# Dealing the v projection out between the qk units and the scores of a windowed attention

### What is the reference?

```python
# x: 2 x 512 x 512; three sublayers, each x = x + f(layernorm(x)); this is the second, local attention
# 16 heads of 32, windows of 256 rows with a stride of 128, so two windows over the first 384 rows of a batch
qkv = (x @ w_qkv + b_qkv)            # q, k, v: 512 columns each
scores = q_window @ k_window.T / sqrt(32)
probs = softmax(scores)
o = (probs @ v_window) @ w_out + b_out
# before it: a cross-attention style embedding; after it: a mixture of 8 experts, top 2
```

### What was edited?

The v matmuls are numbered through, 72 in all, and dealt to the 16 groups: 3 and 5 by turns, and what is left (13) to the last. A group's slot on TensorE is now scores, one unit (while there are any left, the unit two ahead of the group), its share of v. All v tiles go to bank 7, one after another; the units and the first transposed maximum take turns in the three other banks. VectorE evicts a finished v tile behind the maximum of the group in whose slot it ends. The first shifted scores stand ahead of the wait for the last v tile.

```diff
+        MAX_TURN = 2 * DC + 2
+        V_PRODUCTS = 3 * DC
+        V_IN_SLOT = [(3, 5)[n % 2] for n in range(B * NWIN * DC - 1)]
+        V_IN_SLOT.append(V_PRODUCTS * B * AT - sum(V_IN_SLOT))
...
+        def v_tiles_after(n):
+
+            return sum(V_IN_SLOT[:n]) // V_PRODUCTS, sum(V_IN_SLOT[:n + 1]) // V_PRODUCTS
...
 (VectorE)
-            for b in range(B):
-                for n in range(6):
-                    maxima(NWIN * DC * b + n)
-                    if b == 0 and n < DC:
-                        dve.wait_ge(w_out_hi_ready, n + 1)
-                        dve.tensor_tensor(w_out_lo[:, n, :], w_out_sb[:, n, :], w_out_hi[n][:].bitcast(F32),
-                                          ALU.subtract).then_inc(w_out_lo_ready, 1)
-                keep_v(b, 0)
-                maxima(NWIN * DC * b + 6)
-                keep_v(b, 1)
-                maxima(NWIN * DC * b + 7)
-                keep_v(b, 2)
+            for n in range(B * NWIN * DC):
+                maxima(n)
+                if n < DC:
+                    dve.wait_ge(w_out_hi_ready, n + 1)
+                    dve.tensor_tensor(w_out_lo[:, n, :], w_out_sb[:, n, :], w_out_hi[n][:].bitcast(F32),
+                                      ALU.subtract).then_inc(w_out_lo_ready, 1)
+                for m in range(*v_tiles_after(n)):
+                    keep_v(m)
...
 (TensorE)
+            def project_v(first, end):
+
+                for i in range(first, end):
+                    m, (k, n) = i // V_PRODUCTS, divmod(i % V_PRODUCTS, 3)
+                    if i % V_PRODUCTS == 0 and m > 0:
+                        pe.wait_ge(v_ready, m)
+                    w, xt = part_pairs[n]
+                    last = pe.matmul(banks[7], xt[:, k, m * P:(m + 1) * P], w[:, k, 2 * D:3 * D],
+                                     start=(i % V_PRODUCTS == 0), stop=(i % V_PRODUCTS == V_PRODUCTS - 1))
+                    if i % V_PRODUCTS == V_PRODUCTS - 1:
+                        last.then_inc(v_summed, 1)
...
-            for b in range(B):
-                for u in range(2 * DC):
-                    project_qk(b, u)
-                    if b == 1 and u == 0:
-                        turn_max(0)
-                    if u >= 2:
-                        scores(NWIN * DC * b + u - 2)
-                project_v(b, 0)
-                scores(NWIN * DC * b + 6)
-                project_v(b, 1)
-                scores(NWIN * DC * b + 7)
-                project_v(b, 2)
+            for u in range(2):
+                project_qk(0, u)
+            for n in range(B * NWIN * DC):
+                scores(n)
+                if n + 2 == MAX_TURN:
+                    turn_max(0)
+                if n + 2 < B * 2 * DC:
+                    project_qk(*divmod(n + 2, 2 * DC))
+                project_v(sum(V_IN_SLOT[:n]), sum(V_IN_SLOT[:n + 1]))
             pe.wait_ge(slot_ones_ready, 1)
+            shifted_scores(0)
             pe.wait_ge(v_ready, B * AT)
-            shifted_scores(0)
             turn_max(1)
```

More of the change, by code:

```diff
@@ L347, in then, with max_bank @@
                 self.join()
+        MAX_TURN = 2 * DC + 2
+        V_PRODUCTS = 3 * DC
+        V_IN_SLOT = [(3, 5)[n % 2] for n in range(B * NWIN * DC - 1)]
+        V_IN_SLOT.append(V_PRODUCTS * B * AT - sum(V_IN_SLOT))
         def unit_bank(b, u):
-            return (0, 1, 6)[((2 * DC + AT) * b + u) % 3]
+            unit = 2 * DC * b + u
+            return (0, 1, 6)[(unit + (unit >= MAX_TURN)) % 3]
+        def v_tiles_after(n):
+            return sum(V_IN_SLOT[:n]) // V_PRODUCTS, sum(V_IN_SLOT[:n + 1]) // V_PRODUCTS
+        def max_bank(b):
+            return 7 if b == B - 1 else (0, 1, 6)[MAX_TURN % 3]
         def group_of(n):
@@ L705, in keep_max @@
                 act.wait_ge(max_turned, b + 1)
-                act.activation(maxT[:, b, :], banks[7][:, 0:WIN], ACT.Copy).then_inc(maxT_ready, 1)
+                act.activation(maxT[:, b, :], banks[max_bank(b)][:, 0:WIN], ACT.Copy).then_inc(maxT_ready, 1)
             for u in range(2 * DC):
@@ L714, in _ @@
             for u in range(2 * DC):
+                if 2 * DC + u == MAX_TURN:
+                    keep_max(0)
                 keep_qk(1, u)
-                if u == 0:
-                    keep_max(0)
             def exponents(n):
@@ L999, in _, with keep_v @@
             dve.wait_ge(cols_loaded, 48)
-            def keep_v(b, i):
-                m = b * AT + i
+            def keep_v(m):
                 dve.wait_ge(v_summed, m + 1)
-                dve.tensor_tensor(v_sb[:, m, :], banks[unit_bank(b, 2 * DC + i)], b_v_row[:], ALU.add).then_inc(v_ready, 1)
+                dve.tensor_tensor(v_sb[:, m, :], banks[7], b_v_row[:], ALU.add).then_inc(v_ready, 1)
             def maxima(n):
@@ L1368, in _, with free_rotation @@
             part_pairs = ((wq_hi, xnT_hi), (wq_hi, xnT_lo), (wq_lo, xnT_hi))
[L1369 to L1377, removed]
+            def free_rotation(item):
+                if item - 3 == MAX_TURN:
+                    pe.wait_ge(maxT_ready, 1)
+                elif item >= 3:
+                    before_it = item - 3
+                    pe.wait_ge(qk_ready, before_it + 1 - (before_it > MAX_TURN))
             def project_qk(b, u):
@@ L1382, in project_qk @@
                 c = is_k * DC + g
-                free_unit_bank(b, u)
+                unit = 2 * DC * b + u
+                free_rotation(unit + (unit >= MAX_TURN))
                 for k in range(DC):
@@ L1417, in turn_max @@
                 pe.wait_ge(max_ready, NWIN * DC * (b + 1))
-                if b > 0:
-                    pe.wait_ge(maxT_ready, b)
+                if b == 0:
+                    free_rotation(MAX_TURN)
                 for q in range(2):
-                    last = pe.transpose(banks[7][:, q * P:(q + 1) * P],
+                    last = pe.transpose(banks[max_bank(b)][:, q * P:(q + 1) * P],
                                         max_row[:, b, q].rearrange("p h s x -> p (h s x)"), ident[:])
```

### Where does the old version spend its time?

The page is one execution under the profiler, slowest core; times in us unless marked ns, Lnnn a source line. Parts: engine busy times, 40 slices in busy tenths (PEclk is TensorE's granted clock), DMA queues, the critical chain, the costliest instruction groups (busy, mean ns, idle before and its releaser), DMA issues.

```text
span 574.1 us, 10644 instructions
## 1 busy us (share of the span) xinstructions
PE 464.8 (81%) x3130; PEld 363.7 (63%) x3131; DVE 342.2 (60%) x512; ACT 210.0 (37%) x252; POOL 154.2 (27%) x177
## 2 busy tenths in 40 slices
PE   0786896999998999994289999999999999997100
PEld 0563555878765555873168888888888887785100
DVE  3939767684784777887766776662566637431010
ACT  0766553211115555433055444541444525221110
POOL 1538045000001222000212444353343433322321
PEclk9798988999999999995589999999999999998755
DMA  8950002000000000476267898985479867853645
GB/s 276 393 216 1 1 0 115 33 2 1 1 1 1 2 2 2 174 248 202 74 239 231 230 311 264 303 279 160 106 235 315 278 176 219 260 132 107 156 67 164
DMA packets 34500, 85.77 MB, mean 149 GB/s; under 512 B 4928, under 2 KB 4928, under 8 KB 34432
## 3 DMA queue, kind: packets, MB, share of 16 engines
q1 hardware_dynamic: 26608, 71.11, 35.1%
q0 software_dynamic: 5152, 12.06, 10.7%
q10 hardware_dynamic: 2704, 2.12, 1.4%
HBM read 74.54 MB, written 12.85 MB: 152 GB/s over the span
## 4 chain that ended last, share of the span: by engine, by line
PE 65%; DVE 15%; ACT 8%; DMA 5%; issue 4%; POOL 0%; POOLq 0%; PEldq 0%; SPq 0%; DVEq 0%; ACTq 0%
PE bank L1584 19%; PE head_banks L1610 18%; ACT probsT L724 5%; DVE neg_max L1011 4%; PE head_banks L1411 3%; PE head_banks L1437 3%; PE bank L1397 3%; PE head_banks L1629 3%; PE bank L1386 3%; PE bank L1306 2%; PE bank L1508 2%; DMA x_res<-in_x_dram 2%; DMA x_gath<-x_rows,gather_at 2%; DMA sum_rows<-y_sb,add_at 2%; PE head_banks L1558 2%
## 5 line engine op out<-in xcount | busy, mean ns | idle before, releaser
L1036 DVE TENSOR_TENSOR w_lo<-w_raw,w_hi 128x2048 f32 (+1 forms) x32 | 72.5, 2289 | 15.6 <-ACT w_hi L735 15.6
L1584 PE MATMUL bank<-w_hi,xT_hi 128*128 (+1 forms) x152 | 61.8, 407 | 4.1 <-issue 2.6
L1610 PE MATMUL head_banks<-w_hi,hT_hi 128*128 x152 | 61.7, 406 | 3.8 <-DVE hT_lo L1198 3.8
L767 ACT ACTIVATE y_sb<-y_sb,score_col 128x512 f32<-128x512 f32 x23 | 16.6, 723 | 129.8 <-DVE y_sb L1209 129.8
L735 ACT ACTIVATE w_hi<-w_raw 128x2048 f32 (+1 forms) x32 | 60.5, 1912 | 6.8 <-DMA w_raw<-in_L_ffn_W_dram 3.9
L1610 PE MATMUL head_banks<-w_hi,hT_lo 128*128 x152 | 60.1, 396 | 0.0
L1584 PE MATMUL bank<-w_lo,xT_hi 128*128 (+1 forms) x152 | 60.0, 395 | 0.0
L1610 PE MATMUL head_banks<-w_lo,hT_hi 128*128 x152 | 59.8, 393 | 0.0
L1209 DVE TENSOR_TENSOR y_sb<-head_banks,b_row 128x512 f32<-128x512 f32 x23 | 15.9, 692 | 59.5 <-PE head_banks L1610 40.8
L1011 DVE TENSOR_REDUCE neg_max<-head_banks 128x8 f32<-128x2048 f32 x16 | 36.7, 2292 | 20.1 <-PE head_banks L1411 20.1
L1584 PE MATMUL bank<-w_hi,xT_lo 128*128 (+1 forms) x152 | 47.4, 393 | 0.0
(11 more groups left out here) (265 smaller groups left out, 977.5 us busy)
## 6 DMA issues: line engine op xcount, KB each, us to landing
w_raw<-in_L_ffn_W_dram SPq DMA_DIRECT2D x34, 1024.0 KB, 5.8
b_row<-in_L_ffn_b_dram SPq DMA_DIRECT2D x23, 512.0 KB, 5.2
b_row<-in_L_ffn_b_dram SPq DMA_DIRECT2D x23, 256.0 KB, 4.3
ctx_sb<-in_ctx_dram SPq DMA_DIRECT2D x2, 2048.0 KB, 19.2
wq_raw<-in_L_attn_w_qkv_dram SPq DMA_DIRECT2D x4, 768.0 KB, 18.3
sum_rows<-x_res SPq DMA_DIRECT2D x9, 256.0 KB, 4.6
x_res<-in_x_dram SPq DMA_DIRECT2D x2, 1024.0 KB, 9.1
x_rows<-x SPq DMA_DIRECT2D x8, 256.0 KB, 3.0
```

What stands on the lines that cost most here:

```text
L1036: dve.tensor_tensor(w_lo[:, bass.ds(base + q * QCOLS, QCOLS)], w_raw[:, q % 2, :], w_hi[:, bass.ds(base + q * QCOLS, QCOLS)].bitcast(F32), ...
L1584: last = pe.matmul(banks[a], x_part[:, k, :], w[:, bass.ds(s + k * H + a * 512, 512)], start=(k == 0 and x_part is xT_hi and w is w_hi), s ...
L1610: last = pe.matmul(banks[4], h_part[:, k, :], w[:, bass.ds(s + DC * H + k * D, D)], start=(k == 0 and h_part is hT_hi and w is w_hi), stop ...
```

### How long did it take before?

| what | value |
| --- | --- |
| median of 3 runs | 575.4 us (574.63 to 576.08) |
| profiled execution | 575.85 us, span of its trace 574.1 us |
| granted TensorE clock, mean of the span | 0.923 |
| TensorE, VectorE, ScalarE busy, whole span | 464.8, 342.2, 210.0 us |
| stage from 96.0 to 172.2 us: TensorE, VectorE, ScalarE busy | 73.26, 50.49, 12.93 us |
| the same stage: granted clock | 0.98 |
| the same stage: TensorE's scores (L1411) waiting for the maxima (L1011) | 2.0 us in 10 waits, the longest 0.3 us |

### What did the forecast say?

The prediction took slots with a unit and three or five v matmuls as bound by TensorE. It summed 8.7 us of added waits less 2.9 us removed to 5.8 us more, predicting 581.0 us, range 578.6 to 583.0.

### Faster or slower?

The kernel now needs 1.6% more time.

The changed kernel takes 584.39 us (median of 4 runs, 584.13 to 584.92) against 575.33 us before on the same chip: 9.06 us more, ratio 1.0159 (95% interval 1.0141 to 1.0176). The prediction had the direction and not the size: 581.0 us, range 578.6 to 583.0.

A forecast was written before the change was run, and what follows sets the result against it.

The forecast's parts named there:

- The stretch: First qk unit to first shifted scores: 8.7 us added less 2.9 us removed, 5.8 us, nothing behind absorbing it.
- The stalls: TensorE waits added in groups 3, 9, 14, 15 and at the first scores, mostly for v evictions: 8.7 us.
- the short slot of group 14: Group 14 has only three v matmuls under its maximum, so TensorE waits 1.7 us.
- the first scores: They follow unit 1 directly and wait for its eviction (0.58 us) and hand-over: 0.7 us.
- 2.62 + 0.69 us: VectorE: operation after the maximum starts 2.62 us after the maximum's start; the v eviction takes 0.69 us.
- The gain: 2.0 us of waits on the maxima and 0.83 us before the shifted scores removed: at most about 2.9 us.
- The last tile: Group 15: after a wait of about 3.3 us a whole v tile of 2.95 us follows.
- Passed on as it is: Behind the stretch: nothing absorbs the 5.8 us, and the exponents start later by that much.

### Why was the prediction right in direction and wrong in size?

**The main cause.** The change made the six v tiles share one bank, with tiles that end one matmul into a group's slot. The next tile's first matmul then waits for the eviction of the tile before it, and VectorE takes that eviction behind the maximum of the same group. TensorE stood still for 5.4 us in three places (1.5, 0.9 and 3.0 us), and the tile behind the longest wait ran mostly at 1.2 GHz and took 4.76 us instead of 2.93 us. Dealing the matmuls 3, 5, 4, so that tiles end with a slot, took these waits and the low clock away: the stretch from the first qk unit to the first shifted scores fell from 82.78 to 74.79 us (76.09 us before the change), and the whole kernel took 0.9966 (0.9934 to 0.9998) of the time of the kernel before the change. The stretch carries 6.7 of the 9.06 us that the change cost; the rest came behind it.

The Trainium skill, PSUM — Partial Sum Buffer, "Summary: rules for kernel authors", says for reading sums while a matmul runs: "Target a different bank". The trace agrees: the qk units, which take turns in three banks, had no wait for a bank, and the v tiles in their one bank waited 5.4 us.

**The stalls, right in place, a little too large.** The prediction named groups 3, 9 and 15 (of 0 to 15), in whose slots a tile ends after one matmul, the short slot of group 14 and the first scores: 1.8, 1.2, 3.3, 1.7 and 0.7 us, 8.7 in all. The recorded waits are 1.5, 0.9, 3.0, 1.6 and 0.7 us. A recorded wait begins at the modelled end of the matmul ahead of it, so the loss is better read from start to start. In group 15:

```profile
169.77 0.50 PE L1406 MATMUL bank<-wq_lo,xnT_hi 128*128 128x512 f32 x1
173.26 0.79 PE L1406 MATMUL bank<-wq_hi,xnT_hi 128*128 128x512 f32 x1 [2.99 <-DVE v_sb L1017]
```

These two start 3.49 us apart, those around the waits of groups 3 and 9 1.90 and 1.30 us, where a v matmul follows another after 0.23 us (after 0.34 us right behind scores). That makes 1.7, 1.1 and 3.15 us, 5.9 in all, and 8.2 us with group 14 and the first scores. The eviction ended when it was expected: in group 15 at 173.22 us, 3.3 us after the start of the maximum at 169.90 us, as 2.62 + 0.69 us had it.

**The gain, a little too small.** The prediction let the change remove at most 2.9 us, the waits on the maxima and the gap before the shifted scores. The ten short waits and the gap are gone from the list of waits. But the added terms are 8.2 us and 1.8 us for the last tile, 10.0 us, and the stretch grew by 6.7 us, so 3.3 us were removed. With the matmuls dealt 3, 5, 4 it comes out alike: that kernel waits 1.4 + 0.7 = 2.1 us and its stretch is still 1.3 us shorter than before, so 3.4 us were removed. The part beyond 2.9 us was not traced to single rows.

**The last tile, a term put at nothing.** It was put at 2.95 us, its time at full clock, although it was to stand behind 3.3 us of idle time. It took 4.76 us, 1.8 us more. The profile before the change had shown such a fall: behind 3.1 us of idle time ahead of the first unit, three units (36 matmuls) took 8.08 us at a mean granted clock of 0.79, where the 12 matmuls of one unit took 2.11 us later.

```profile
96.07 8.08 PE bank L1386 x36
```

The Trainium skill, TensorE: Matmul & The Clock Gate, "What's actually happening", puts it as "the default state is throttled, and activity releases the throttle". The trace agrees: the granted clock was 0.50 after the wait and 0.94 at the tile's end. But the wait of 3.0 us was not what brought the fall here: the clock fell at 170.2 us, and the wait began at 170.27 us. With the wait filled by 12 matmuls whose sums nobody reads the clock fell all the same, behind 1.6 us of idle time in group 14; with that idle time filled by 6 such matmuls instead, the wait alone sufficed, and the tile took 4.59 us.

**The stretch, near by luck in part.** Forecast were 8.7 - 2.9 = 5.8 us, measured 8.2 + 1.8 - 3.3 = 6.7 us. The stalls too large by 0.5 us and the gain too small by 0.4 us hid half of the 1.8 us that the clock cost. (575.4 + 5.8 us make 581.2 us, where the forecast says 581.0.)

**Passed on as it is, the step that failed.** The prediction took it that the exponents start later by what the stretch loses and that the time moves by just that. The stretch lost 6.7 us, but behind it the trace of the changed kernel is another 2.5 us longer. About 1.4 us of that lie between the second and the seventh expert tile, where two weight loads stand in the chain of waits, and 1.1 us in the second product of the last expert tile with rows, which took 8.48 us instead of 7.38 us at a granted clock of 0.65 instead of 0.77:

```profile
525.89:533.27 7.38, 7.36 (x24) 5.55 (x24) 0.00 (x0) 0.00 (x0) 1.26 (x3) 0.77 0.46 99
532.96:541.44 8.48, 8.46 (x24) 6.42 (x24) 0.00 (x0) 0.00 (x0) 1.22 (x3) 0.65 0.41 85
```

(The first row is of the kernel before.) The kernel before, delayed by 8.19 us of extra matmuls and nothing else, became 11.6 us slower (9.0 to 14.2), more than the delay; and the four kernels with extra matmuls, whose stretch was 5.4 to 8.2 us longer than before, took 405.75 to 405.87 us behind their first shifted scores, the two with the v matmuls dealt otherwise (3, 5, 4, or only the last two slots changed) 404.34 and 403.83 us. Why a late start costs this is open: one late kernel showed no weight load in that part of its chain, and with the 8.19 us delay that second product took 7.26 us. The miss in the time is mostly this step: 2.5 us of the 3.4 us between 581.0 and 584.39 us, and 0.9 us the stretch.

### What carries over to other kernels?

When work in pieces is dealt into gaps, look at where each piece's buffer is handed over: let a sum end at the end of a slot, so that its eviction has the next slot to hide behind, or give it a second bank (which no run here tried). One number per list (3, 5, 4 instead of 3, 5) separated 8 us of loss from a small gain here. Where slots of TensorE run thin and idle, look in the rows at what the granted clock does behind such a stretch and price the work there by it: here it was 1.8 us for one tile. And give a delay ahead of a long later part a range instead of passing it on exactly: here 6.7 us of delay became some 9 us.

### What did the runs show of the hardware that was not expected?

Filling an idle stretch of TensorE did not save the clock here when another lay shortly before it: 12 unread matmuls in place of the 3.0 us wait took 4.34 us at a granted clock near 0.6 although TensorE was busy from 171.41 us on. In that kernel the idle time before was 1.61 us; in the two kernels with 1.38 us and one more matmul in the slot, and a tile right behind the scores, the granted clock stayed at 1.00.

In these kernels the clock fell behind an idle stretch and not in it, so the slow work can stand behind the wrong wait. In the changed kernel it fell at 170.2 us, at the very start of the 2.99 us wait and 1.5 us behind the idle time of 1.61 us. With the wait filled by 12 unread matmuls it fell 1.6 us behind such an idle time, while TensorE was busy. With the idle time of 1.61 us filled instead, the granted clock was 1.00 through the 2.99 us wait and fell 0.4 us behind it.
